# Later loads for the maxima stage, and five more tiles of h kept on chip

## What was changed

SyncE now waits, after its cap loads in the source stage, until all 49 source tiles have been transposed, before it issues the node tiles and the weights. Of h, tiles 9, 29, 49, 69 and 89 now also stay in SBUF, in a buffer of their own: they are neither stored nor loaded. All five have t % 4 == 1. So that the program can choose buffers by tile number, ScalarE's loop of the h stage is now unrolled (as VectorE's and GpSimd's there were already), and semaphore counts are taken from how often a ring buffer was used.

```diff
                 pipelined(sp, ET, [(0, load_caps)])
 
+                sp.wait_ge(a_xt, ET * C)
                 for t in range(4):
                     sp.dma_start(p1_x[:, t, :, :], node_rows(x, t, False)).then_inc(p_x[t], 16)
...
         kept_h = sb("kept_h", [P, (NT + 3) // 4, C, TILE])
         hs = sb("hs", [P, 3, C, TILE])
+        MORE = tuple(range(9, NT - 4, 20))
+        more_h = sb("more_h", [P, len(MORE), C, TILE])
         EARLY = NT - 9
 
-        def is_kept(w):
-            return w.slot(4) == 3
+        def stays(t):
+
+            return t % 4 == 3 or t in MORE
+
+        def ring_uses(s, tiles):
+
+            return sum(1 for t in tiles if t % 4 == s and not stays(t))
...
-        def h_tile(ring, w):
-
-            if is_kept(w):
-                return kept_h[:, ds(w.turn(4), 1), :, :].rearrange("p o c n -> p (o c) n")
-            return ring[:, w.slot(4), :, :]
+        def h_tile(t):
+
+            if t in MORE:
+                return more_h[:, MORE.index(t), :, :]
+            return kept_h[:, t // 4, :, :] if t % 4 == 3 else hs[:, t % 4, :, :]
...
-                    if not is_kept(w):
-                        slot_free(act, q_st, w)
+                    if not stays(w.t):
+                        need(act, q_st[w.t % 4], 16 * ring_uses(w.t % 4, range(w.t)))
...
                 def store_h(w):
-                    if is_kept(w) or (w.base is None and w.t >= NT - 4):
+                    if stays(w.t) or w.t >= NT - 4:
                         return
...
-                pipelined(act, NT, [(0, copy_xt), (1, add_bias), (2, store_h)])
-                all_stored(act, q_st, NT - 4, slots=3)
+                unrolled(NT, [(0, copy_xt), (1, add_bias), (2, store_h)])
+                for s in range(3):
+                    act.wait_ge(q_st[s], 16 * ring_uses(s, range(NT - 4)))
...
-                    if s != 3:
+                    if not stays(u):
                         sp.wait_ge(r_th, w.t - 3)
                         sp.dma_start(hs[:, s, :, :].rearrange("p c n -> p (c n)"),
                                      h_t[u:u + 1, :, :].rearrange("o p n -> (o p) n")).then_inc(r_h[s], 16)
...
-                    source = kept_h[:, tile_of(w) // 4, :, :] if s == 3 else hs[:, s, :, :]
-                    if s != 3:
-                        need(act, r_h[s], w.t // 4 * 16)
+                    source = h_tile(tile_of(w))
+                    if not stays(tile_of(w)):
+                        need(act, r_h[s], 16 * ring_uses(s, range(tile_of(w), NT - 4)))
```

More of the change, by code:

```diff
@@ L1289, in add_bias @@
                         act.wait_ge(q_h, w.t * C + m + 1)
-                        nc.scalar.activation(part(h_tile(hs, w), m, n),
+                        nc.scalar.activation(part(h_tile(w.t), m, n),
                                              part(ps_h[:, w.slot(2), :, :], m, n),
@@ L1343, in statistics @@
                         dve.wait_ge(q_hc, w.t * C + m + 1)
-                        v.bn_stats(out=h_stats[:, m, ds(w.t * 6, 6)], in_=part(h_tile(hs, w), m, n)
+                        v.bn_stats(out=h_stats[:, m, ds(w.t * 6, 6)], in_=part(h_tile(w.t), m, n)
                                    ).then_inc(q_bn, 1)
```

## The computation

```python
x1 = layernorm(x + L0(x, src, dst))          # 50000 nodes x 256, 25000 edges
# L0: e = relu((x[dst] - x[src]) @ theta.T + theta_b + x[src] @ phi.T + phi_b); segment_max over dst; 0 where no edge
loop_msg = ccorr(x1, loop_rel) @ w_loop
msg = ccorr(x1[src], edge_attr) @ w_in
h = segment_sum(msg, dst) * norm + w_bias + loop_msg
mean, var = h.mean(axis=0), h.var(axis=0)    # over all nodes
h = (h - mean) * rsqrt(var + 1e-5) * bn_gamma + bn_beta
out = layernorm(x1 + tanh(h))
```

## Baseline

| what | value |
|---|---|
| median of 3 runs | 2145.96 us |
| the profiled execution's own time | 2147.83 us |
| its span in the profile | 2146.0 us |
| busy over the span: PE / DVE / ACT / POOL | 84% / 80% / 60% / 66% |
| DMA moved in all | 509.04 MB, mean 237 GB/s |
| h loads of the last stage (`hs<-h_t`) | 71 of 512 KB, median 11.8 us from issue to landing |
| h stores (`h_t<-hs`) | 71 of 512 KB, median 3.0 us to landing |
| x1 loads of both h stages (`x_ring<-x`) | 191 of 512 KB, median 10.2 us |
| output stores (`out<-r_yo`) | 97 of 512 KB, median 6.6 us |

### Profiler output for the unedited kernel

One profiled execution on the slowest core, in us unless ns is written; L12 is line 12 of the kernel. 1 busy time (PEld: TensorE's weight loads), 2 busy tenths in 40 slices (PEclk: granted clock), 3 DMA queues, 4 the chain that ended last, 5 costly groups with the idle time before them and its releaser, 6 DMA issues. The chain is left out here.

```text
span 2146.0 us, 34758 instructions
## 1 busy us (share of the span) xinstructions
PE 1792.5 (84%) x9434; PEld 1380.0 (64%) x9434; DVE 1719.2 (80%) x4090; ACT 1279.2 (60%) x2255; POOL 1425.5 (66%) x1481
## 2 busy tenths in 40 slices
PE   6999988889888895999999979998899886555554
PEld 4888867777777772555555557777777775444443
DVE  6999968778787884888888867676767677888887
ACT  3666648778877872233333324444444448999998
POOL 6777747777777775877777637777777772333332
PEclk9999999999999997999999989999999996555555
DMA  4777768778777764666666546666666546999997
GB/s 130 222 224 223 225 206 254 237 236 241 232 228 227 225 215 159 211 204 199 207 200 206 179 174 231 223 208 211 201 210 200 198 160 243 419 419 417 395 390 301
DMA packets 192899, 509.04 MB, mean 237 GB/s; under 512 B 40240, under 2 KB 64846, under 8 KB 192824
## 3 DMA queue, kind: packets, MB, share of 16 engines
q1 hardware_dynamic: 82268, 228.87, 33.5%
q10 hardware_dynamic: 54108, 191.89, 22.8%
q0 software_dynamic: 56448, 87.51, 15.0%
HBM read 383.73 MB, written 191.11 MB: 268 GB/s over the span
## 5 line engine op out<-in xcount | busy, mean ns | idle before, releaser
L489 POOL DMA_INDIRECT ag<-agg_rows,ptr x392 | 393.1, 1003 | 147.7 <-issue 116.8
L489 POOL DMA_INDIRECT mg<-max_rows,ptr x392 | 391.2, 998 | 139.9 <-issue 115.0
L874 PE MATMUL p_ps_a<-w_dst,p_xt_sb 128*128 128x256 f32 x1568 | 365.3, 387 | 28.5 <-ACT p_xt_sb L895 28.5
L1260 PE MATMUL q_ps_h<-q_xt,w_h 128*128 128x512 f32 x1176 | 325.0, 412 | 52.5 <-DVE an L1336 52.4
L874 PEld LDWEIGHTS p_ps_a<-w_dst,p_xt_sb 128*128 128x128 f32 x1568 | 295.5, 193 | 72.4 <-ACT p_xt_sb L895 28.8
L523 PE MATMUL ps_y<-ident,th 128*128 128x128 f32 (+1 forms) x784 | 189.6, 422 | 161.9 <-ACT th L1427 160.2
L523 PEld LDWEIGHTS ps_y<-ident,th 128*128 128x128 f32 (+1 forms) x784 | 151.3, 220 | 199.9 <-ACT th L1427 197.9
L1260 PEld LDWEIGHTS q_ps_h<-q_xt,w_h 128*128 128x128 f32 x1176 | 209.2, 191 | 99.5 <-issue 63.7
L489 POOL DMA_INDIRECT xs<-in_x,src_cols x196 | 199.3, 1017 | 70.6 <-issue 68.1
L489 POOL DMA_INDIRECT b_xs_sb<-x,src_cols x196 | 196.6, 1003 | 67.8 <-issue 48.1
L1336 DVE TENSOR_SCALAR an<-ag,norm_node 128x256 f32<-128x256 f32 x392 | 120.7, 369 | 127.2 <-DMA ag<-agg_rows,ptr 126.8
(11 more groups left out here) (144 smaller groups left out, 3695.7 us busy)
## 6 DMA issues: line engine op xcount, KB each, us to landing
x_ring<-x SPq DMA_DIRECT2D x191, 512.0 KB, 10.2
p_x<-in_x SPq DMA_DIRECT2D x97, 512.0 KB, 4.7
x<-yo ACTq DMA_DIRECT2D x97, 512.0 KB
out<-r_yo ACTq DMA_DIRECT2D x97, 512.0 KB, 6.6
h_t<-hs ACTq DMA_DIRECT2D x71, 512.0 KB, 3.0
hs<-h_t SPq DMA_DIRECT2D x71, 512.0 KB, 11.8
max_rows<-rows ACTq DMA_DIRECT2D x49, 512.0 KB, 3.6
agg_rows<-b_rows_sb ACTq DMA_DIRECT2D x49, 512.0 KB, 5.3
```

The lines of the kernel that those rows point to most:

```text
L489: nc.gpsimd.indirect_dma_start(out=dest[:, w.slot(4), j, :], out_offset=None, in_=table, in_offset=bass.IndirectOffsetOnAxis(ap=cols[:, w. ...
L874: mm = nc.tensor.matmul(ps_a[0:n, w.slot(2), j, :], xt[:, w.slot(2), c, j * P:j * P + n], w_dst[:, c, :], start=(c == 0), stop=(c == C - 1))
L1260: nc.tensor.matmul(part(ps_h[:, s, :, :], m, n), w_h[kw][:, c, m * P:(m + 1) * P], part(xt[kx][:, s, :, :], c, n), start=(k + c == 0), sto ...
```

## Timing with the edit

About level: a run takes 0.32% less time than it did.

| | before | after |
|---|---|---|
| median of 12 runs each | 2147.19 us | 2139.53 us |
| lowest to highest | 2143.79 to 2151.59 us | 2137.89 to 2143.27 us |
| span of the profiled execution | 2146.0 us | 2140.5 us |
| h loads / h stores of the last two stages | 71 / 71 | 66 / 66 |
| DMA moved in all | 509.04 MB | 503.83 MB |

The ratio after to before is 0.9968, with a 95% interval of 0.9959 to 0.9977. By the medians the kernel is 7.7 us faster (2147.19 - 2139.53), by the ratio 6.9 us. The ratios in this document are estimates of their own and not quotients of the medians (here 0.9964), so the gains read from them differ by a microsecond or two.

A forecast was written before the change was run, and what follows sets the result against it. The prediction took ScalarE and the DMA engines, both full, to bound the last stage, and the wait for the last gather to limit the source stage's end. 2145.96 - 5.0 - 1.5 gave about 2139.5 us, range 2134.5 to 2145.5.

The forecast's parts named there:

- the h loads: Last stage: five loads of h fewer, 2.62 MB or 6.3 us of DMA time at 413 GB/s, counted as 5.0 us gained.
- the end of the source stage: Source stage's end: with loads held back, the last gather and the chain behind it come sooner, counted as 1.5 us gained.
- the base: Whole kernel: the time before the change from which the prediction subtracted its gains, 2145.96 us.
- the discount: Last stage: 5.0 us counted, against 6.3 us of DMA time; tiles 89 and 69 fall where ScalarE sets the pace.
- a side remark: Source stage's end: the late loads share the DMA engines with the last stores; no separate size given.
- SyncE's own issues would hold the join: Before the maxima stage: SyncE's issues start near 277.5 and end near 292.7 us, just before the join lets it begin.
- The unrolled loop and the five stores: h stage: not bound by its stores, and ScalarE's unrolled loop should cost nothing.
- The slower side: Join and first maxima tiles held 7 us, early skips worth nothing, only 2 us back: 2151 us; chance of slower 0.05.

## Afterwards

### Why the prediction was right, and which step was wrong

**The main cause.** Over most of the last stage the DMA engines are full (share 1.01 to 1.03) while ScalarE has almost no slack, and a load of h that is not made frees DMA time that ScalarE would have waited for. With five tiles kept, and without the wait of SyncE, the kernel took 2138.45 us against 2146.29 (ratio 0.9956, interval 0.9942 to 0.9970). With the same tiles kept but five loads of the same size put back, for which ScalarE does not wait, it took 2145.64 us. So by the medians 7.2 of the 7.8 us hang on the five loads being made at all. The rest, that ScalarE has fewer loads to wait for, the five stores left out and the unrolled loop (2147.41 us alone, no effect), brought 0.65 us together, which is not clear of noise (ratio 0.9993, interval 0.9983 to 1.0003).

**The total was right, and its closeness is luck.** 2139.5 us were forecast, in a range of 2134.5 to 2145.5, and 2139.53 measured. It came out so close because the misses offset each other: the h loads brought 2.8 us more than the 5.0 us counted for them, the end of the source stage none of its 1.5 us, and the base was 1.2 us lower than the later median of before (2145.96 against 2147.19).

**The h loads: right in mechanism, a term sized too small.** The prediction put five loads at 6.3 us of DMA time and counted 5.0, since two of them, of tiles 89 and 69, fall early in the stage, where ScalarE sets the pace. With the five tiles kept and no wait of SyncE the kernel gained 7.8 us by the medians (6.4 to 12.4 us by the interval, from six runs), and the last stage became 9.0 us shorter. Putting five loads back cost 6.5 us of stage and 7.2 us of time, near the 6.3 us worked out from the bytes, so the discount was wrong as a number. Whether its reason holds is open. Keeping only the two early tiles shortened the stage by 2.6 us and the time by 1.8 us (2146.16 to 2144.34), with an interval that holds zero. Keeping only the two late ones, 9 and 29, shortened the stage by 6.1 us, but the time by only 3.1 us (2146.16 to 2143.06; 1.5 to 5.2 us by the interval). The bytes of two loads are 2.5 us at 413 GB/s, which fits both times, so no difference between early and late loads is shown by the times. One profile each points to one: after 2040 us ScalarE waited 7.2 us for h loads with the early two kept, 3.7 us with the late two, and 7.4 us before.

**The end of the source stage: this step failed.** The prediction had the chain behind the last gather move up and counted a gain of 1.5 us, with the late loads sharing the DMA engines with the last stores as a side remark. The chain did move up: TensorE's 2.20 us wait for the gather was gone, the pointers were ready 2.4 us sooner, and the last store of maximum rows went out 1.5 us sooner (at 290.39 us in place of 291.91). What failed is the overlap. The join waits for that store to land, and the loads issued from 277.3 us on were now being moved beside it (DMA share 1.00 in place of 0.66 from 282 to 290 us). With the wait alone the store took 6.1 us to land, where the last two took 2.9 us at most with the node tiles loaded early, and the maxima stage began 6.6 us after its issue in place of 3.3. The kernel took 2147.82 us against 2146.29, ratio 1.0003 (0.9995 to 1.0012): no gain, and a loss that is not clear of noise. The prediction feared that SyncE's own issues would hold the join, ending near 292.7 us. They ended at 288.7, because they went out faster (node tiles in 2.21 us in place of 3.60), and were never what it waited for.

**The unrolled loop and the five stores.** The prediction gave them nothing. The unrolled loop alone was 1.0002 (0.9991 to 1.0014) of the kernel before.

**The slower side.** Its two conditions were a join held for 7 us and early tiles worth nothing. The maxima stage began 1.0 us later with the whole change and 1.7 us later with the wait alone. Without the wait its start varied by 2.0 us between six profiled kernels (294.9 to 296.9 us), so neither is a sure loss. The early tiles were worth 2.6 us of stage, and in the time a worth of nothing is not excluded.

### What to carry to other kernels

When the DMA engines are full and the engine that consumes has little slack, count a transfer that is left out at its full time on the DMA engines: here 6.3 us worked out from the bytes, 7.2 us measured. That one left out late in the stage is worth more than an early one is only hinted at here, by one profile each, and has to be tried. Before moving prefetches of the next stage later to clear the way for a gather, look at what the join really waits for; if it is the landing of the last stores, the same loads now meet them, and the gain inside the stage doesn't reach the end. Test the parts of a change alone: here one part brought everything and the other nothing that could be measured.

### What the runs showed of the hardware that was not expected

The DMA engines do not deliver a fixed rate when they are full. Two windows of the kernel before, each of 120 us in the last stage (the last two columns are the DMA share and GB/s):

```profile
core 0: us, PE busy (x) PEld busy (x) DVE busy (x) ACT busy (x) POOL busy (x), PEclk, DMA share, GB/s
1860.00:1980.00 120.00, 66.97 (x273) 53.33 (x272) 105.55 (x384) 116.14 (x205) 41.21 (x70) 0.50 1.03 418
1980.00:2100.00 120.00, 62.97 (x256) 50.18 (x256) 101.00 (x357) 110.90 (x194) 39.65 (x66) 0.50 1.01 393
```

The same two windows with five tiles kept and no wait:

```profile
1860.00:1980.00 120.00, 67.10 (x273) 53.50 (x274) 105.52 (x384) 116.90 (x207) 41.27 (x71) 0.50 1.02 410
1980.00:2100.00 120.00, 67.85 (x277) 54.24 (x278) 106.02 (x380) 117.01 (x207) 41.88 (x69) 0.50 1.02 403
```

The share stays at 1.01 to 1.03, but the rate falls from 418 to 393 GB/s before, and only from 410 to 403 with five loads fewer. The fall repeats with SyncE's wait alone (417 to 393) and with the loop unrolled alone (417 to 389). A busy share of one thus hides a difference of 6% in what is moved. The cause was not found.

The Trainium skill (DMA: Bandwidth & Descriptors, section "Where 436 GB/s comes from") states a ceiling of 435.2 GB/s set by the SBUF ports. The trace agrees in so far as no window here passed it: 418 GB/s was the highest of these four.

The queueing falls on the loads alone. In the kernel before the h loads issued from 1860 to 1900 us landed after 10.0 us and those from 2060 to 2100 us after 13.4 (medians), the x1 loads on the same queue after 8.5 and 12.0; the output stores on ScalarE's queue stayed at 6.7 and 6.9 us.
